# Attention and FP4 feed-forward on eight cores: output projection kept in transposed layout, rstd folded into the quantisation scale, norms of three chunks on ScalarE, six runs instead of eight

## The chip, the cores and the metric

One Trainium2 chip, eight cores. Every core runs the same program on its own rows; there is no traffic between cores. The metric is device time in microseconds (us) of the slowest core. TensorE is called PE, VectorE DVE, ScalarE ACT, GpSimd POOL, SyncE SP.

## What is computed

A layer norm, causal attention with 16 heads of width 8 over 2048 tokens of width 128, a residual, a second layer norm and a feed-forward of inner width 352 whose inputs and weights go through blockwise FP4 rounding (blocks of 16). All inputs are float32.

```python
def fp4_quant_dequant(x):                       # blocks of 16 along the last dim
    scale = jnp.maximum(jnp.max(jnp.abs(xb), axis=-1, keepdims=True) / 6.0, 1e-12)
    idx = jnp.searchsorted(_MID, jnp.abs(xb / scale))
    return _GRID[idx] * jnp.sign(xb) * scale

x = L0_attn_x                                   # (1, 2048, 128)
a = layernorm(x)
q, k, v = a @ Wq.T, *split(a @ Wkv.T)           # 16 heads of 8
sim = causal_mask(q * 8 ** -0.5 @ k.T)
e = jnp.exp(sim - max(sim))
x = x + (e @ v / (sum(e) + 1e-8)) @ Wo.T
f = fp4(layernorm(x))
h = silu(f @ fp4(w_gate).T) * (f @ fp4(w_up).T)
return x + fp4(h) @ fp4(w_down).T
```

## The kernel before, in words

Each core owns every eighth token, 256 rows, and sees all keys in an order of its own (`x_keys`, four chunks of 512 tokens). Its queries are block "q"; the blocks are "q", 0, 1, 2, 3.

**Set-up of a block.** Load, `ln_stats` on DVE (L1042, L1045), `ln_rstd` on POOL (L858, L860), `ln_norm` on DVE (L1052), transposes on PE (L1220) and a copy by ACT (L967), the projection on PE (L1226, values L1230). Q and K are then split into three bfloat16 parts whose sum is the float32 value: ACT casts part 1 (L952 or L942), DVE subtracts it (`rest_1`, L719 or L724, into `qk_rest`), ACT casts part 2 (L946), DVE subtracts again (`part_3`, L728). For block 3 POOL does the two subtractions. The parts are spread by DMA (L814 on SP's queue, L882 on POOL's) over partitions of `QP` and `KP`, six rows a block, so that one bfloat16 product of 96 rows gives the float32 score.

**Scores.** A unit is a stretch of 32-row groups (16 queries x 2 heads in a row group) of one quad of heads. Per bank of 512 keys: four products (L1159), a mask product for the last 256 keys of a row group (L1164), and one reduction on DVE to the row maximum (L1024). After the last bank of a unit DVE takes the maximum (L1031), POOL splits it in parts (L895 to L901), PE transposes them (L1235) and ACT writes them into `QP` (L982), so that the maximum is subtracted inside the product that follows.

**Probabilities and values.** A run is a stretch of row groups of one quad: `RUNS`, eight of them, give ten units. Per 128 keys: the product again with keys on the partitions (L1180), exponential on ACT (L932) into a ring of 12 buffers, causal selection on POOL for diagonal tiles (L851), value products into one bank (L1207), which ACT empties at the end of a run (`acc`, L938).

**Output and feed-forward, per segment of 128 queries.** `out_T` transposes the sums (L1240), DVE adds 1e-8, takes the reciprocal and multiplies (L1071, L1073, L1077), `attn_T` transposes (L1244) and ACT copies (L987), `out_proj` (L1247), the residual (L1085), `f_stats` (L1089, L1091), `f_rstd` on POOL (L905, L907), `f_norm` (L1095), nine quantisation steps `quant` (L772 to L790) for each of two halves, `f_T` (L1251), `gate_up` (L1260; ACT L959; DVE L1105, L1108), nine steps on h, `h_T` (L1267), `down` (L1275, L1115), the store (L818). The weights go through the same nine steps (jobs "w" and "wd"). Segment 1 comes last.

**What sets the order.** A planner in the kernel (`make_orders`) lists every step with the engines it uses and a duration for each, and lays out one order an engine; the engines then run these orders word for word, each in order, and wait on semaphores. At a free engine it takes, among the steps that are ready within `PATIENCE` of the first, the one with the lowest `rank`. It also hands out seven PSUM banks; at most `BANK_SHARE` of them hold scores (3) and probability products (1). `WEIGHTS_BEHIND` says after which unit's maximum the weight quantisation may start.

```python
RUNS = [(0, 2, 3), (0, 2, 2), (0, 4, 1), (0, 4, 0), (2, 8, 2), (2, 8, 3), (4, 8, 0), (4, 8, 1)]
BANK_SHARE = {"score": 3, "prob": 1}
WEIGHTS_BEHIND = len(UNITS) - 1
POOL_JOBS = {"w": (8,), "wd": (), "x": (), "h": (6, 7, 8)}
```

## Time and profile before

| what | value |
|---|---|
| runs shown, median (lowest, highest) | 110.99 us (110.61 to 112.05) |
| profiled execution, its own time | 111.48 us |
| span of its slowest core (core 6) | 109.7 us |
| spans of the eight cores | 107.5 to 109.7 us |
| granted TensorE clock, per core | 0.984 to 1.000 |
| busy PE / DVE / ACT / POOL | 97.3 / 91.2 / 70.1 / 50.9 us |

The span runs from the first to the last instruction of a core; 1.8 us of the profiled time lie outside it. PE's busy time counts its warming products (L1129, 20.7 us) and overlapping ends of products. All times of day below are microseconds from the start of the span.

### The profile page before, as it was taken

The numbers are of one execution on the slowest core, as the hardware profiler recorded it, in microseconds if no ns is written. First come the engines' busy times: TensorE is split into PE (matmuls) and PEld (weight loads), VectorE is DVE, ScalarE is ACT, GpSimd is POOL, SyncE is SP. The second block draws the span as 40 slices with busy tenths as digits, with TensorE's granted clock in tenths as the row PEclk, the third lists the DMA queues.
The fourth block names the chain that finished last, engine by engine and source line by source line (L and its number), as shares of the span: only waits on it lengthen the run. The fifth ranks groups of instructions, "written<-read, shape, count | busy, mean of one in ns | idle before, by whom it ended". The sixth has DMA issues, their size and how long they took to land.

```text
span 109.7 us, 5480 instructions; the slowest of 8 cores (107.5 to 109.7 us)
## 1 busy us (share of the span) xinstructions
PE 97.3 (89%) x2315; PEld 76.3 (70%) x2315; DVE 91.2 (83%) x284; ACT 70.1 (64%) x160; POOL 50.9 (46%) x162
## 2 busy tenths in 40 slices
PE   2969999989978998699999999979899797929997
PEld 2958777757657774576776667868668565919896
DVE  4838999698999999999999999999957706994941
ACT  3970347937846967299998798969898773002220
POOL 7553659736968644501561144616662250209000
PEclk9999999999999999999999999999999999999999
DMA  1986085898630200000000000000000000000000
GB/s 22 256 254 197 3 215 160 254 269 215 182 106 0 54 9 6 0 6 0 6 0 6 6 0 6 6 6 6 6 0 6 6 0 0 6 0 0 6 24 24
DMA packets 4823, 6.38 MB, mean 58 GB/s; under 512 B 640, under 2 KB 3712, under 8 KB 4800
## 3 DMA queue, kind: packets, MB, share of 16 engines
q1 hardware_dynamic: 4032, 4.21, 14.1%
q0 software_dynamic: 480, 1.31, 4.2%
q10 hardware_dynamic: 288, 0.52, 2.0%
q8 instruction: 18, 0.29, 1.1%
q14 instruction: 5, 0.04, 0.1%
HBM read 1.98 MB, written 0.13 MB: 19 GB/s over the span
## 4 chain that ended last, share of the span: by engine, by line
DVE 49%; PE 35%; DMA 7%; issue 3%; ACT 3%; POOL 1%; SPq 0%; ACTq 0%
DVE part_max L1024 37%; DMA x_sb<-x_keys 7%; PE ps L1129 6%; PE ps L1207 5%; PE ps L1180 5%; PE ps L1226 4%; PE ps L1230 3%; PE ps L1260 2%; PE ps L1275 2%; DVE stats L1042 2%; PE ps L1220 1%; PE ps L1159 1%; DVE neg_max L1031 1%; ACT probs L932 1%; DVE xn L1052 1%
## 5 line engine op out<-in xcount | busy, mean ns | idle before, releaser
L932 ACT ACTIVATE probs<-ps 128x384 f32<-128x384 f32 (+6 forms) x104 | 42.8, 453 | 8.6 <-PE ps L1180 6.2
L1024 DVE TENSOR_REDUCE part_max<-ps 128x1 f32<-128x512 f32 (+2 forms) x74 | 44.2, 669 | 0.4 <-PE ps L1159 0.4
L1180 PE MATMUL ps<-QP,KP 128*32 128x256 bf16 (+11 forms) x704 | 34.8, 249 | 1.0 <-issue 0.7
L1159 PE MATMUL ps<-KP,QP 128*32 128x512 bf16 (+1 forms) x320 | 28.6, 360 | 1.1 <-DVE part_max L1024 0.6
L1207 PE MATMUL ps<-probs,V 128*9 128x128 f32 (+11 forms) x704 | 27.9, 248 | 0.6 <-POOL probs L851 0.6
L851 POOL TENSOR_SCALAR_AFFINE_SELECT probs<-probs 128x64 f32<-128x64 f32 (+1 forms) x72 | 18.6, 270 | 18.2 <-ACT probs L932 17.0
L1180 PEld LDWEIGHTS ps<-QP,KP 128*32 128x32 bf16 x704 | 18.6, 96 | 7.0 <-DVE part_max L1024 1.8
L1129 PE MATMUL ps<-ident_b 128*128 128x128 bf16 x298 | 20.7, 230 | 2.0 <-POOL ident_b L838 2.0
L1129 PEld LDWEIGHTS ps<-ident_b 128*128 128x128 bf16 x298 | 19.6, 104 | 2.7 <-POOL ident_b L838 2.0
L1207 PEld LDWEIGHTS ps<-probs,V 128*9 128x9 f32 x704 | 16.0, 90 | 3.7 <-POOL probs L851 0.9
L1159 PEld LDWEIGHTS ps<-KP,QP 128*32 128x32 bf16 x320 | 9.8, 95 | 4.3 <-DVE part_max L1024 1.2
L1164 PE MATMUL ps<-strip_mask,ident_b 128*32 128x256 bf16 x128 | 8.9, 272 | 0.0
L982 ACT CAST QP<-ps 3x512 bf16<-3x512 f32 (+1 forms) x10 | 4.9, 494 | 3.2 <-PE ps L1235 3.0
L895 POOL CAST neg_parts<-neg_max 128x4 bf16<-128x4 f32 (+1 forms) x10 | 2.3, 226 | 9.2 <-DVE neg_max L1031 9.2
L1226 PE MATMUL ps<-xn_T,wa 128*128 128x512 f32 (+1 forms) x10 | 5.1, 596 | 0.2
L1235 PE MATMUL ps<-ident_b,neg_parts 128*3 128x128 bf16 x32 | 3.4, 218 | 2.0 <-DVE part_max L1024 1.7
L860 POOL TENSOR_TENSOR rstd<-var_eps,minus_half 128x4 f32<-128x4 f32 (+1 forms) x5 | 5.0, 1002 | 0.4
L946 ACT CAST parts<-qk_rest 128x512 bf16<-128x512 f32 x5 | 3.1, 618 | 3.3 <-DVE qk_rest L719 2.3
L1230 PEld LDWEIGHTS ps<-wa,xn_T 128*128 128x128 f32 x32 | 4.2, 193 | 1.4 <-issue 1.4
L882 POOL DMA_DIRECT2D KP<-parts x8 | 4.5, 561 | 0.6 <-ACT parts L952 0.6
L1220 PE MATMUL ps<-ident,xn 128*128 128x128 f32 x18 | 3.6, 297 | 1.1 <-DVE xn L1052 1.1
L1052 DVE TENSOR_SCALAR xn<-x_sb,mean_var,rstd 128x128 f32<-128x128 f32 x16 | 4.5, 351 | 0.1
(106 smaller groups left out, 128.7 us busy)
## 6 DMA issues: line engine op xcount, KB each, us to landing
KP<-parts SPq DMA_DIRECT2D x16, 128.0 KB, 2.8
KP<-parts POOLq DMA_DIRECT2D x8, 128.0 KB, 2.9
x_sb<-x_keys SPq DMA_DIRECT2D x3, 256.0 KB, 7.7
QP<-parts SPq DMA_DIRECT2D x4, 128.0 KB, 2.6
...
```

The costliest lines, as they stand in the source:

```text
L851: nc.gpsimd.affine_select(out=newest, in_=newest, compare_op=ALU.is_ge, fill=0.0, base=CORES - 1, pattern=[[0, heads], [CORES, SUB]], chan ...
L860: nc.gpsimd.tensor_tensor(rstd[:, k, 0:t], var_eps[:, k, 0:t], minus_half[:, 0:t], ALU.pow).then_inc(rstd_done, 1)
L932: nc.scalar.activation(probs[:, i % P_RING, 0:n], ps[:, bank_of[step], 0:n], ACT.Exp).then_inc(prob_done, 1)
L1024: ins = nc.vector.tensor_reduce(maxima[:, slots[0]:slots[-1] + 1:slots[-1] - slots[0] or 1], pieces, AX_X, ALU.max)
L1052: nc.vector.tensor_scalar(xn[:, n, t], tokens[:, t], mean_var[:, n, t, 0:1], rstd[:, n, t:t + 1], ALU.subtract, ALU.mult).then_inc(xn_done, 1)
L1129: pe.matmul(ps[:, ACC_BANK, OWN:OWN + P], ident_b[:], ident_b[:], start=True, stop=True, skip_group_check=True)
L1159: mm = pe.matmul(ps[GROUP * h:GROUP * (h + 1), slot, col:col + w], QP[:, 2 * g + k, head, GROUP * r:GROUP * (r + 1)], KP[:, 2 * g + k, k0: ...
L1164: mm = pe.matmul(ps[GROUP * h:GROUP * (h + 1), slot, col - STRIP:col], ident_b[:, 0:GROUP], strip_mask[:], start=False, stop=True, skip_gr ...
L1180: mm = pe.matmul(tile[c:c + GROUP, k * w:(k + 1) * w], KP[:, pair, kt * P + c:kt * P + c + GROUP], QP[:, pair, :, subs.start * SUB:subs.st ...
L1207: mm = pe.matmul(ps[rows:rows + DH + 1, ACC_BANK, end - n:end], V1[:, kt, g * QUAD + h, :], probs[:, i % P_RING, h % heads * n:(h % heads ...
L1226: mm = pe.matmul(bank[:, 0:w], wq if a[0] == "q" else wk, xn_T[:, n, 0:w], start=True, stop=True)
L1230: mm = pe.matmul(bank[:, t * P:(t + 1) * P], xn_T[:, n, t * P:(t + 1) * P], wv, start=True, stop=True)
```

## The change

- **Split of Q and K on PE.** The projection stays in its bank. A cast writes part 1 (L715, on DVE or ACT by the list `CASTS_ON_VEC`), PE adds minus the identity times the part into the bank (L1233), the next cast gives part 2, and again part 3. `qk_rest` and the subtractions L719, L724 and L728 go. The query scale and the head layout move into a prepared weight `wq_heads` (two products L1253).
- **Norms.** `ln_norm` of chunks 0, 1 and 3 runs on ACT (L962) with a bias from DVE (L1075); chunk 2 and "q" stay on DVE.
- **Loads.** SP loads "q" and chunk 0, and chunks 1 to 3 once chunk 0 is there; the feed-forward weights follow the last spread. Wo comes by a load of its own, `w_out`, laid out over 4 x 32 rows with zeros.
- **Masks.** Two 256-wide strips in one bank get one mask product of 512 columns (L1181).
- **Runs.** Six runs and eight units.
- **Output.** `norm_out`: a product with `den_rows` (L1275) puts each head's denominator on that head's rows, DVE takes the reciprocal of that whole tile (L1093, 128 or 256 columns) and multiplies (L1095); `attn` stays transposed and feeds the projection, four accumulated products a segment (L1286). `attn_T` goes.
- **rstd.** `f_norm` subtracts the mean and divides by 6 without waiting for `f_rstd`; `f_rstd` enters at quantisation steps 1 and 3.
- **Planner.** Steps are ordered by the longest way to the end minus a bias instead of by `rank`; `BANK_SHARE` is 5 and 2; weights may be quantised two units earlier; POOL takes steps 6 to 8 of "wd", of x for segment 0 and of h for segment 0.

```diff
-RUNS = [(0, 2, 3), (0, 2, 2), (0, 4, 1), (0, 4, 0), (2, 8, 2), (2, 8, 3), (4, 8, 0), (4, 8, 1)]
+RUNS = [(0, 4, 1), (0, 4, 2), (0, 8, 0), (0, 8, 3), (4, 8, 1), (4, 8, 2)]
-SPLIT_ON_VEC = ("q", 0, 1, 2)
-WEIGHTS_BEHIND = len(UNITS) - 1
-POOL_JOBS = {"w": (8,), "wd": (), "x": (), "h": (6, 7, 8)}
-ACT_LOADS = (1,)
+CASTS_ON_VEC = (("q", 0), ("q", 2), (0, 0), (1, 0), (1, 2), (2, 0), (3, 1))
+NORM_ON_ACT = (0, 1, 3)
+WEIGHTS_BEHIND = len(UNITS) - 3
+POOL_JOBS = {"w": (), "wd": (6, 7, 8), "x": (6, 7, 8), "h": (6, 7, 8), "last h": ()}
-BANK_SHARE = {"score": 3, "prob": 1}
+BANK_SHARE = {"score": 5, "prob": 2}
...
+                    if c > 0:
+                        sp.wait_ge(x_loaded[0], 16)
                     sp.dma_start(x_sb[:, c], x_keys[c]).then_inc(x_loaded[c], 16)
...
+                elif kind in ("part_2", "part_3"):
+                    b, part = a[0], ("part_2", "part_3").index(kind)
+                    wait_cast(pe, b, part)
+                    pe.wait_ge(idents_ready, 2)
+                    pe.matmul(ps[:, bank_of["proj", b]], minus_ident_b[:], parts[:, block_no(b), part], start=False, stop=True,
+                              skip_group_check=True).then_inc(rest_filled, 1)
...
+                    for t in range(block_tiles(b)):
+                        nc.scalar.activation(xn[:, n, t], tokens[:, t], ACT.Identity, scale=rstd[:, n, t:t + 1],
+                                             bias=norm_bias[:, n, t:t + 1]).then_inc(xn_done["act"], 1)
...
-                        if diagonal:
-                            for h in range(QUAD):
-                                mm = pe.matmul(ps[GROUP * h:GROUP * (h + 1), slot, col - STRIP:col], ident_b[:, 0:GROUP],
-                                               strip_mask[:], start=False, stop=True, skip_group_check=True)
+                    masked = STRIP * sum(diagonal for *_, diagonal, _ in banks)
+                    if masked:
+                        for h in range(QUAD):
+                            mm = pe.matmul(ps[GROUP * h:GROUP * (h + 1), slot, col - masked:col], ident_b[:, 0:GROUP],
+                                           strip_mask[:, 0:masked], start=False, stop=True, skip_group_check=True)
...
-                    nc.vector.tensor_scalar(den[:, run, 0:n], heads[:, :, :, DH], DEN_EPS, None, ALU.add).then_inc(den_done, 1)
-                    vec.wait_ge(den_done, out_no[step] + 1)
-                    nc.vector.reciprocal(rden[:, run, 0:n], den[:, run, 0:n]).then_inc(rden_done, 1)
+                    nc.vector.reciprocal(rden[:, g, cols], ps[:, bank_of[step], 0:n]).then_inc(rden_done, 1)
                     vec.wait_ge(rden_done, out_no[step] + 1)
+                    nc.vector.tensor_tensor(attn[:, g, cols], acc_sb[:, g, cols], rden[:, g, cols],
+                                            ALU.mult).then_inc(shared_drained["vec"], 1)
...
-                    vec.wait_ge(f_rstd_done, m + 1)
-                    nc.vector.tensor_scalar(fx[:, m], x1[:, m], f_mean_var[:, m, 0:1], f_rstd[:, m:m + 1],
+                    vec.wait_ge(f_means_done, m + 1)
+                    nc.vector.tensor_scalar(fx[:, m], x1[:, m], f_mean_var[:, m, 0:1], 1.0 / 6.0,
                                             ALU.subtract, ALU.mult).then_inc(f_norm_done, 1)
```

**Where instructions move.** First DVE, from the statistics of the last chunks to the first score reductions. `xn` is the normed input, `parts` the bfloat16 parts, `part_max` the row maxima. Before:

```order
20 L1042 BN_STATS stats<-x_sb 128x6 x4
21 L1045 BN_AGGR mean_var<-stats 128x2 x4
22 L719 TENSOR_TENSOR qk_rest<-ps,parts 128x512
23 L1052 TENSOR_SCALAR xn<-x_sb,mean_var,rstd 128x128 x4
24 L728 TENSOR_TENSOR parts<-qk_rest,parts 128x512
25 L719 TENSOR_TENSOR qk_rest<-ps,parts 128x512
26 L728 TENSOR_TENSOR parts<-qk_rest,parts 128x512
27 L1052 TENSOR_SCALAR xn<-x_sb,mean_var,rstd 128x128 x4
28 L719 TENSOR_TENSOR qk_rest<-ps,parts 128x512
29 L1024 TENSOR_REDUCE part_max<-ps 128x1 x2
```

Of the change, same engine and place:

```order
22 L1059 BN_STATS stats<-x_sb 128x6 x4
23 L1062 BN_AGGR mean_var<-stats 128x2 x4
24 L1069 TENSOR_SCALAR xn<-x_sb,mean_var,rstd 128x128 x4
25 L715 CAST parts<-ps 128x512
26 L1075 SCALAR_TENSOR_TENSOR norm_bias<-mean_var,rstd 128x4
27 L715 CAST parts<-ps 128x512 x2
28 L1041 TENSOR_REDUCE part_max<-ps 128x1 x6
29 L715 CAST parts<-ps 128x512
30 L1041 TENSOR_REDUCE part_max<-ps 128x1
```

The subtractions are gone, one norm of four tiles is left instead of two, and six score reductions stand in a row behind the set-up.

Second DVE, at the last units. `wgu_in` and `wd_in` are the weights, `q_scale`, `q_a` and `q_m` work tiles of the quantisation. Before, all of it stands behind the last maximum (L1031):

```order
57 L1024 TENSOR_REDUCE part_max<-ps 128x1 x12
58 L1024 TENSOR_REDUCE part_max<-ps 128x2
59 L1031 TENSOR_REDUCE neg_max<-part_max 128x4
60 L772 TENSOR_REDUCE q_scale<-wgu_in 128x22 x2
61 L774 TENSOR_SCALAR q_scale<-q_scale 128x22 x2
62 L776 RECIPROCAL q_scale<-q_scale 128x22 x2
63 L779 SCALAR_TENSOR_TENSOR q_a<-wgu_in,q_scale 128x352 x2
```

Of the change, the end of it:

```order
72 L1041 TENSOR_REDUCE part_max<-ps 128x1 x6
73 L803 TENSOR_TENSOR wgu_in<-q_a,q_scale 128x352
74 L1041 TENSOR_REDUCE part_max<-ps 128x2
75 L1048 TENSOR_REDUCE neg_max<-part_max 128x4
76 L1093 RECIPROCAL rden<-ps 128x256
77 L1095 TENSOR_TENSOR attn<-acc_sb,rden 128x256
78 L1093 RECIPROCAL rden<-ps 128x128
79 L1095 TENSOR_TENSOR attn<-acc_sb,rden 128x128
80 L1093 RECIPROCAL rden<-ps 128x128
81 L1095 TENSOR_TENSOR attn<-acc_sb,rden 128x128
82 L1093 RECIPROCAL rden<-ps 128x256
83 L1095 TENSOR_TENSOR attn<-acc_sb,rden 128x256
```

The gate and up weights are quantised between the reductions of the last two units, and four runs are normalised in one go right behind the last maximum.

Third POOL, at the end of the attention. Before:

```order
91 L851 AFFINE_SELECT probs<-probs 128x64
92 L790 TENSOR_TENSOR wgu_in<-q_a,q_scale 128x352 x2
93 L851 AFFINE_SELECT probs<-probs 128x4x16 x7
94 L851 AFFINE_SELECT probs<-probs 128x64
95 L905 TENSOR_SCALAR f_var_eps<-f_mean_var 128x1
96 L907 TENSOR_TENSOR f_rstd<-f_var_eps,minus_half 128x1
97 L851 AFFINE_SELECT probs<-probs 128x4x16 x7
98 L851 AFFINE_SELECT probs<-probs 128x64
```

Of the change:

```order
80 L799 TENSOR_TENSOR q_a<-q_a,q_m 128x352
81 L801 TENSOR_TENSOR q_a<-q_a,q_m 128x352
82 L803 TENSOR_TENSOR wd_in<-q_a,q_scale 128x352
83 L870 AFFINE_SELECT probs<-probs 128x4x16 x2
84 L927 TENSOR_SCALAR f_var_eps<-f_mean_var 128x1
85 L929 TENSOR_TENSOR f_rstd<-f_var_eps,minus_half 128x1
86 L932 TENSOR_SCALAR f_rstd<-f_rstd 128x1
87 L870 AFFINE_SELECT probs<-probs 128x4x16 x5
88 L870 AFFINE_SELECT probs<-probs 128x64
89 L799 TENSOR_TENSOR q_a<-q_a,q_m 128x64 x2
90 L801 TENSOR_TENSOR q_a<-q_a,q_m 128x64 x2
91 L803 TENSOR_TENSOR fx<-q_a,q_scale 128x64 x2
```

Three steps on the down weights stand ahead of the selections of the last run, and six steps on x of segment 0 behind them.

## Rows read from the trace of the kernel before

**Rows 1.** The page: its head, part 1, part 4 (chain by engine).
```profile
span 109.7 us, 5480 instructions; the slowest of 8 cores (107.5 to 109.7 us)
...
PE 97.3 (89%) x2315; PEld 76.3 (70%) x2315; DVE 91.2 (83%) x284; ACT 70.1 (64%) x160; POOL 50.9 (46%) x162
...
DVE 49%; PE 35%; DMA 7%; issue 3%; ACT 3%; POOL 1%; SPq 0%; ACTq 0%
```

**Rows 2.** Busy time by stretch: from:to, length, then busy us of each engine.
```profile
54.20:62.20 8.00, 8.00 (x256) 5.74 (x248) 7.94 (x15) 6.68 (x18) 2.74 (x13) 1.00 0.01 4
62.20:70.20 8.00, 7.95 (x260) 5.76 (x260) 7.97 (x15) 7.46 (x18) 3.96 (x18) 1.00 0.01 4
...
73.60:90.30 16.70, 15.21 (x508) 11.91 (x507) 11.02 (x50) 14.18 (x35) 8.00 (x20) 1.00 0.02 4
```

**Rows 3.** DVE's timeline, set-up: start, length, engine, line, what, idle before.
```profile
5.01 0.49 DVE L1042 BATCH_NORM_STATS2 stats<-x_q 128x6 f32<-128x128 f32 x2
...
8.57 0.87 DVE L1042 BATCH_NORM_STATS2 stats<-x_sb 128x6 f32<-128x128 f32 x4 [0.92 <-DMA x_sb<-x_keys]
...
18.75 0.69 DVE L728 TENSOR_TENSOR parts<-qk_rest,parts 128x512 bf16<-128x512 f32 x1
...
23.47 1.02 DVE L1024 TENSOR_REDUCE part_max<-ps 128x1 f32<-128x512 f32 x2
```

**Rows 4.** PE's timeline, the first scores.
```profile
22.55 0.40 PE L1159 MATMUL ps<-KP,QP 128*32 128x512 bf16 x4 [0.34 <-DMA KP<-parts]
```

**Rows 5.** The chain of waits in order of time: start, length, what.
```profile
24.19 0.22 PE ps L1159 x4
24.41 0.11 PE ps L1164 x4
...
54.39 7.78 DVE part_max L1024 x13
...
75.09 0.22 PE ps L1207 x8
75.31 0.22 PE ps L1180 x8
```

**Rows 6.** Groups by line and shape, DVE: xcount | busy, mean ns.
```profile
L1052 DVE TENSOR_SCALAR xn<-x_sb,mean_var,rstd 128x128 f32<-128x128 f32 x16 | 4.5, 351 | 0.1
...
L776 DVE RECIPROCAL q_scale<-q_scale 128x22 f32<-128x22 f32 x3 | 0.7, 261 | 0.0
...
L776 DVE RECIPROCAL q_scale<-q_scale 128x4 f32<-128x4 f32 x4 | 0.6, 178 | 0.0
```

**Rows 7.** DVE's timeline behind the last score, and the tail.
```profile
70.18 0.17 DVE L1031 TENSOR_REDUCE neg_max<-part_max 128x4 f32<-128x16 f32 x1
70.27 0.94 DVE L772 TENSOR_REDUCE q_scale<-wgu_in 128x22 f32<-128x352 f32 x2
...
75.30 0.51 DVE L772 TENSOR_REDUCE q_scale<-wd_in 128x22 f32<-128x352 f32 x1
...
93.32 0.29 DVE L1085 TENSOR_TENSOR x<-ps,x_q 128x128 f32<-128x128 f32 x1
...
96.06 0.29 DVE L774 TENSOR_SCALAR q_scale<-q_scale 128x4 f32<-128x4 f32 x2
...
101.95 0.34 DVE L772 TENSOR_REDUCE q_scale<-hg 128x11 f32<-128x176 f32 x1
...
105.18 0.34 DVE L790 TENSOR_TENSOR hg<-q_a,q_scale 128x176 f32<-128x176 f32 x1
```

**Rows 8.** POOL's timeline, last two stretches.
```profile
75.03 1.74 POOL L790 TENSOR_TENSOR wgu_in<-q_a,q_scale 128x352 f32<-128x352 f32 x2 [3.20 <-DVE q_a L788]
...
83.63 0.58 POOL L907 TENSOR_TENSOR f_rstd<-f_var_eps,minus_half 128x1 f32<-128x1 f32 x1
...
88.65 1.35 POOL L851 TENSOR_SCALAR_AFFINE_SELECT probs<-probs 128x64 f32<-128x64 f32 x5 [0.68 <-ACT probs L932]
```

**Rows 9.** ACT's timeline, the last runs.
```profile
71.99 0.58 ACT L982 CAST QP<-ps 3x512 bf16<-3x512 f32 x1 [0.22 <-PE ps L1235]
...
83.16 2.78 ACT L932 ACTIVATE probs<-ps 128x512 f32<-128x512 f32 x5 [0.33 <-PE ps L1180]
...
90.35 0.27 ACT L938 COPY acc_sb<-ps 128x128 f32<-128x128 f32 x1 [0.25 <-PE ps L1207]
```

456 lines of the change are left out of this document (243 added, 213 removed).

## The prediction

> **What bounds the kernel now.** I read the page first: the chain that ended last is DVE for 49% and PE for 35% of a span of 109.7 us, and both are busy for over four fifths of it [rows 1]. Then the busy times by stretch and DVE's and PE's timelines, which cut the run in four stages. In the first, up to 23.47, blocks are set up; chunk 0 is only looked at from 8.57 on, after an idle wait for its load, its third part is written at 19.44, and the first score products start at 22.55 after waiting for a spread [rows 3, 4]. In the second, from 23.47 to the last maximum at 70.18, DVE reduces scores without a pause: 13 reductions take 7.78 us, 0.598 each, and DVE is busy 7.94 and 7.97 of 8.00 us [rows 2, 5, 7]. PE is in flight all that time too, ACT over four fifths of it [rows 2]. In the third, to 90.3, scores are done and two whole runs of probabilities and values remain; PE and ACT carry it while DVE has slack (PE busy 15.2, ACT 14.2, DVE 11.0 of 16.7) [rows 2]. It ends when ACT empties the last sums at 90.35 [rows 9]. The fourth is a serial tail of 19.4 us. What a shift of work is worth depends on the stage that it leaves and the one that it enters.
>
> **Stage 1, up to the first reduction.** The load of chunk 0 no longer shares the engines of the DMA with three more chunks and the feed-forward weights. The queries' block, issued in front, was used at 5.01 [rows 3]; I take chunk 0 as there by about 5.2, so DVE's own queue decides: memsets and denominator preparation to 5.4, statistics of "q" to 6.15, two scalings of Wq (0.4), then chunk 0 at 6.55 instead of 8.57. From there I walk the new orders with the old durations. Statistics end at 7.75; POOL has rstd by 9.2, the bias is at 9.35, ACT norms four tiles by 10.4 (no row shows that form; 0.27 each from the copies of 128 columns, bounds 0.2 and 0.35 [rows 6, 9]). The projection ends at 12.5, DVE casts part 1 at 13.4 to 14.0, PE subtracts, ACT casts part 2 by 15.2 and part 3 by 16.9. Before, part 3 was there at 19.44 and scores began 3.1 later [rows 3, 4], so the spread would be in at 20.0. But PE's order now puts the transposes of chunk 3 ahead of the first score; they need ACT's norm of chunk 3, which needs the bias behind rstd of POOL at 18.4, so ACT ends at 19.4, the transposes at 20.4, one more subtraction at 20.65. First reduction 21.2: **2.3 us earlier** than 23.47. Both ends: no gain at all if those waits run one into another, 3.0 if the spread alone decides.
>
> **Stage 2, to the last maximum.** DVE has 72 reductions instead of 74: 72 x 0.598 = 43.1. Seven maxima ahead of the last, 0.17 each, 1.2 [rows 7]. One cast of a part, 0.6. And now the two gate and up jobs lie in this stage, at a price read where they ran alone: 70.27 to 75.30 for steps 0 to 7, 5.0 us [rows 7], plus two of step 8, of which one ahead of the last maximum (0.5), and some 0.5 for the pipeline starts that pairs shared: 6.0. Sum 50.9 against 46.7 (23.47 to 70.18): **4.2 later**, last maximum at 72.1. This takes the removed subtractions and norms at nothing more than stage 1 already counted: twelve norms of 0.35 us [rows 6] and seven subtractions leave DVE ahead of the first reduction, where waits, not DVE, decide.
>
> Does PE follow? Four score products take 0.22, a mask 0.11, eight probability products 0.22, eight value products of 128 columns 0.22 [rows 5]. Between the products that transpose the sixth and the seventh maximum the new order has 13 score banks and masks (3.2), probabilities of 9,024 columns for ACT (3.8 at 0.22 per 512), value products (3.8) and the transposes (0.2): 11.0 us, against 11.1 that DVE needs. Between the seventh and the eighth it is 9.5 against 10.9. That is 94% over 21.9 us; in the three dense stretches before (45.7 to 70.2) the same sum gives 23.2 of 24.5, 95%, and DVE never waited. ACT needs 11.2 and 8.3 by 0.545 per 512 columns [rows 9]. So I add nothing, but there is no cover left: this is the stage where the forecast can break. One mask product for two strips streams as many columns; it saves 32 issues and no time.
>
> **Stage 3, to the last value product.** Before it lasts from 70.18 to 90.3, 20.1 us, with two runs to do. Now one run and the end of another remain. From the last maximum POOL, PE and ACT need 2.3 us to have it in `QP` (70.18 to 72.5) [rows 7, 9], which gives 74.4 for PE's first product of the last run. ACT has three narrow ones left (0.7) and then nine of 0.545, so the ninth ends at 80.1, and the bank limit holds PE's tenth to that. PE then has 6.7 us in its order: four output projections (0.9), the gate and up transposes (1.0), one `den_rows` product, the rest of the probabilities (1.1), the value products (2.8), three more projections (0.7); at 0.22 per pair of passes it ends the value products at 86.1.
>
> POOL is what comes in later. DVE's four normalisations after the last maximum hold two reciprocals of 256 columns and two of 128. No row shows one so wide. The reciprocal of 22 columns takes 261 ns and that of 4 takes 178, 4.6 ns a column, where other operations of DVE gain about 1 ns a column (0.351 for 128) [rows 6]. So 128 columns are 0.75 and 256 are 1.34 us from above, and 0.35 and 0.5 from below; from start to start I take 0.6 and 1.1, nearer to the upper end, since the reciprocal's own rows give it. The eight instructions are then 5.0 us, to 77.2; the rest of the gate and up step and six steps of the down weights end at 80.1. POOL's three steps on 352 columns take 0.87 each [rows 8] to 82.8, and only then come the selections of the last run, whose first input was ready at 80.1. Two selections (0.27 each), `f_rstd` with its new third instruction (1.3), six more selections: the last at 86.3. So the last value product ends at 86.6: stage 3 takes 14.5 and is **5.6 shorter**.
>
> On the reciprocal the rows say a cost that grows with columns. The Trainium skill, "VectorE: DVE Perf Modes", in its walkthrough of the pipeline ("First, the fixed hardware budget"), says that reciprocal is an iterative divide with a repeat count of 8. By the 0.96 GHz of that page's specifications this would be an estimated 8.3 ns a column; the trace's slope is 4.6, so the trace does not confirm the count but has the same direction. By the rule the four normalisations would be 2.8 us longer.
>
> **Stage 4, the tail.** Before, 90.3 to 109.7. What gets shorter: the copy and transpose of `attn_T`, and `f_norm` no longer waits for POOL's power (the residual at 93.32, `f_norm` at 95.42). What takes its place: the reciprocal of 128 columns; six POOL steps on x of segment 0 (64 columns, 0.33 each from the 176 column form and the small ones, 1.9 in all) behind the last selection, to 88.2; and on PE the transposes of x segment 0 and of the down weights ahead of the last projection, to 89.2. The normalised sums are ready at 88.3, so the residual starts at 89.5 against 93.32, and not at 88.6. Then DVE: statistics, `f_norm` and two maxima to 91.4; four instructions of the gate of segment 0 (1.45), which before filled the wait for rstd; steps 1 to 8 of x, 2.05 as in 96.06 to 98.1 [rows 7]; to 94.95. Transposes, projection and tanh need 1.97 as before, but six paired steps on h of segment 0 keep DVE to 97.3; gate 1.6; steps on h of segment 1 from 98.9, 3.7 as before (101.8 to 105.52 [rows 7]), to 102.6; and 4.2 from there to the end as before (105.5 to 109.7). End 106.8. The tail takes 20.2, **0.8 longer**: folding rstd moves a wait, it does not remove one, because the work that filled it now stands in its place.
>
> **Sum.** 109.7 - 2.3 + 4.2 - 5.6 + 0.8 = 106.8, that is 2.9 us less. The profiled time was 111.48 for 109.7; the median of the runs shown is 110.99, 0.5 lower. 110.99 - 2.9 = 108.1; I say 108.0.
>
> **The rivals.**
> - *More comes out.* For it: reciprocals near their lower bound would end the down weights 2 us sooner, POOL would be free when the last run's probabilities come, the value products would end at about 85.5 and the transposes on PE no longer hold the projection. Start of scores at 20.5. Together 2.3 us less: 105.7. Against it: the slope of the reciprocal [rows 6] and an ACT order that holds PE to 80.1 anyway. Chance 0.17.
> - *Reciprocals cost more than I take, and POOL's queue passes it on.* Each microsecond on DVE between 72.1 and 77.2 delays the down weights, the selections behind them and the last value products by one, since PE is only 0.5 ahead. If a column costs half as much again as measured [rows 6], 6.9 ns for each of 768 columns, 1.8 us come on top: 109.8, no measurable change. Against it: the slope there is taken from 18 columns and fixed parts may hide in it. Chance 0.17. By the Trainium skill's rule above ("VectorE: DVE Perf Modes") the same queue would give 110.8.
> - *The start gives nothing.* Chunk 0 lands late, or bias, rstd and casts on three engines wait in turn; the first reduction stays at 23.5: 110.3. For it: DVE's order has the bias of chunk 3 ahead of three casts. Chance 0.09.
> - *Slower: PE becomes the bound.* In stage 2 PE has 20.5 us of products for 21.9. Before, in the last stretch with two kinds of products and waits on ACT and POOL (71.6 to 89.5), 15.1 us of such work took 17.9, 0.84. If the new stage 2 runs at 0.78, it takes 26.2, 4.3 more, and the 11 us behind it 1.6 more: 114. It decides from about 0.79 down; at 0.84 it costs 3. Against it: five score banks instead of three let PE run 3 us ahead. Chance 0.12.
>
> **How the numbers follow.** The forecast, 108.0, has 0.45, with a range of its own from 106.5 to 109.6. Some 0.07 of it lie above 108.8, where "faster by over 2%" ends (2% is about what a measurement of this kernel can tell from no change). Faster: 0.38 + 0.17 + 0.03 of the reciprocal and start cases = 0.58. Within 2%: 0.07 + 0.14 + 0.09 = 0.30. Slower: 0.12. The range takes in the first three rivals: 105.0 to 111.4.
>
> **What would show it.** First reduction near 21.2 and its wait on PE's transposes or a spread; DVE without idle time from there to a last maximum near 72; an ACT emptying of the last run near 86.6 after a wait on POOL's selections; the residual of segment 1 near 89.5; 17 us from there to the end; reciprocals of 128 columns at 0.6 to 0.75 us. The prediction is wrong if DVE waits for PE for more than 2 us between the sixth and the eighth maximum, or if the first reduction is not before 22.5.

## The result and the profile after

| | before | after |
|---|---|---|
| median of 4 runs, us | 111.41 (110.61 to 112.05) | 118.55 (118.36 to 119.40) |
| ratio | 1 | 1.061, 95% interval 1.049 to 1.073 |
| profiled execution, us | 111.48 | 118.54 |
| span of its slowest core, us | 109.7 | 116.6 |
| busy PE, DVE, ACT, POOL, us | 97.3, 91.2, 70.1, 50.9 | 102.4, 92.5, 69.3, 53.9 |

The change makes the kernel 6% slower. The forecast was 108.0, so there are 10.5 us to explain. In a few executions of any of these kernels the cores of one die run at a lower granted clock and take some per cent longer; such runs stay out of the ratios. First the page of the kernel after: head, part 1, the clock in 40 slices, and the chain that ended last, by engine and by line.

```profile
span 116.6 us, 5162 instructions; the slowest of 8 cores (113.1 to 116.6 us)
...
PE 102.4 (88%) x2162; PEld 80.1 (69%) x2166; DVE 92.5 (79%) x255; ACT 69.3 (59%) x155; POOL 53.9 (46%) x174
...
PEclk9999999999999999999999999999589999558999
...
PE 57%; DVE 30%; POOL 4%; ACT 4%; issue 4%; POOLq 0%; DVEq 0%
DVE part_max L1041 16%; PE ps L1145 16%; PE ps L1224 11%; PE ps L1197 10%; PE ps L1175 7%; DVE rden L1093 5%; PE ps L1300 2%; PE ps L1286 2%; ACT probs L954 2%; PE ps L1315 2%; DVE parts L715 2%; DVE attn L1095 1%; POOL KP L906 1%; ACT xn L962 1%; PE ps L1181 1%
```

Against [rows 1] the chain went from DVE (49%) to PE (57%), and 16% of it is line 1145, which computes nothing: these are the products that keep PE warm. PE's granted clock falls twice, where on the core that [rows 1] show it stood at full speed throughout. DVE's timeline gives the stages: the first reduction, the last maximum with the four normalisations behind it, the residuals of both segments (L1101) and the last two sums.

```profile
22.11 3.68 DVE L1041 TENSOR_REDUCE part_max<-ps 128x1 f32<-128x512 f32 x6 [1.45 <-PE ps L1181]
...
74.53 0.17 DVE L1048 TENSOR_REDUCE neg_max<-part_max 128x4 f32<-128x16 f32 x1
74.62 1.75 DVE L1093 RECIPROCAL rden<-ps 128x256 f32<-128x256 f32 x1
...
76.74 0.95 DVE L1093 RECIPROCAL rden<-ps 128x128 f32<-128x128 f32 x1
...
79.13 1.75 DVE L1093 RECIPROCAL rden<-ps 128x256 f32<-128x256 f32 x1
80.92 0.42 DVE L1095 TENSOR_TENSOR attn<-acc_sb,rden 128x256 f32<-128x256 f32 x1
...
87.53 0.29 DVE L1101 TENSOR_TENSOR x<-ps,x_q 128x128 f32<-128x128 f32 x1 [3.47 <-PE ps L1286]
...
95.20 0.29 DVE L1101 TENSOR_TENSOR x<-ps,x_q 128x128 f32<-128x128 f32 x1 [0.58 <-PE ps L1286]
...
112.22 0.29 DVE L1131 TENSOR_TENSOR y_sb<-ps,x 128x128 f32<-128x128 f32 x1 [2.28 <-PE ps L1315]
```

A reciprocal of 256 columns is 1.75 us and one of 128 is 0.95. The difference of the two, 0.794 us for 128 columns, is 6.2 ns a column. The four normalisations last from 74.62 to 81.3, 6.7 us. ACT empties the last sums at 92.37:

```profile
92.37 0.37 ACT L969 ACTIVATE acc_sb<-ps,den_eps 128x128 f32<-128x128 f32 x1 [1.71 <-PE ps L1224]
```

PE's timeline shows what hangs on them (the three waits in front), what is missing at 96 to 100, and what stands behind the last product that computes something (L1315).

```profile
76.88 0.24 PE L1197 MATMUL ps<-QP,KP 128*32 128x64 bf16 x8 [0.58 <-DVE attn L1095]
...
79.36 0.62 PE L1197 MATMUL ps<-QP,KP 128*32 128x256 bf16 x16 [1.06 <-DVE attn L1095]
81.40 0.40 PE L1197 MATMUL ps<-QP,KP 128*32 128x256 bf16 x8 [1.41 <-DVE attn L1095]
...
95.00 1.36 PE L1300 MATMUL ps<-wgu_T,fxq_T 128*128 128x176 f32 x8
100.27 0.45 PE L1291 MATMUL ps<-ident,fx 128*128 128x128 f32 x1 [3.91 <-DVE fx L803]
101.16 2.69 PE L1300 MATMUL ps<-wgu_T,fxq_T 128*128 128x176 f32 x8 [0.45 <-ACT fxq_T L1005]
103.64 3.86 PE L1145 MATMUL ps<-ident_b 128*128 128x128 bf16 x48
...
111.06 1.12 PE L1315 MATMUL ps<-wd_T,hq_T 88*128 88x128 f32 x8
112.02 4.35 PE L1145 MATMUL ps<-ident_b 128*128 128x128 bf16 x75
```

The eight gate and up products of segment 0 take 1.36 us at 95.00, the same eight of segment 1 take 2.69 at 101.16, and 75 idle products run until 116.37, 3.9 us after the last sum is ready (112.51). The busy time by stretch (from:to, length, busy PE, PEld, DVE, ACT, POOL, clock, DMA share, GB/s) shows why:

```profile
75.00:80.00 5.00, 3.15 (x93) 1.91 (x92) 4.90 (x7) 1.98 (x6) 1.66 (x7) 1.00 0.00 0
80.00:82.00 2.00, 0.60 (x20) 0.55 (x24) 1.97 (x4) 0.90 (x2) 0.00 (x0) 0.97 0.03 8
82.00:84.00 2.00, 2.00 (x48) 1.61 (x40) 1.83 (x6) 1.42 (x3) 0.00 (x0) 0.50 0.00 0
...
98.00:100.00 2.00, 0.00 (x0) 0.00 (x0) 2.00 (x16) 0.00 (x0) 0.00 (x0) 0.73 0.00 0
102.00:104.00 2.00, 2.00 (x11) 1.86 (x10) 0.91 (x4) 0.43 (x2) 1.85 (x4) 0.50 0.04 8
```

PE, whose clock was at its upper level of 2.4 GHz, is busy for 3.75 of 7 us from 75 to 82 and works at 1.2 GHz afterwards; it happens again behind the pause that starts at 96.36. The first fall comes on cores 0, 1, 2 and 6. Core 4 of the same execution, like 3, 5 and 7, keeps its clock there with the same three waits:

```profile
78.00:80.00 2.00, 0.58 (x24) 0.29 (x19) 1.97 (x3) 1.08 (x2) 0.00 (x0) 1.00 0.03 8
80.00:82.00 2.00, 2.00 (x92) 1.92 (x84) 1.86 (x6) 1.52 (x4) 0.00 (x0) 1.00 0.00 0
...
96.00:98.00 2.00, 0.62 (x2) 0.39 (x3) 2.00 (x14) 0.27 (x1) 0.00 (x0) 0.50 0.00 0
```

From the last maximum to the last emptying the four cores that keep their clock take 16.2 us, core 0 takes 17.8 and cores 1, 2 and 6 take 18.3 to 18.5. The second fall stands on all eight cores. The span of core 4 is 113.1.

### The profile page after: what moved, and what is told of

Read it like the earlier page. It is cut to its first block, busy times and chain, and to the rows that moved or that the text cites. A ratio compares the mean times of both kernels' runs of the same rounds, so it can differ in the third digit from the quotient of the medians.

```text
span 116.6 us, 5162 instructions; the slowest of 8 cores (113.1 to 116.6 us)
## 1 busy us (share of the span) xinstructions
PE 102.4 (88%) x2162; PEld 80.1 (69%) x2166; DVE 92.5 (79%) x255; ACT 69.3 (59%) x155; POOL 53.9 (46%) x174
## 3 DMA queue, kind: packets, MB, share of 16 engines
q1 hardware_dynamic: 3888, 4.34, 15.8%
## 4 chain that ended last, share of the span: by engine, by line
PE 57%; DVE 30%; POOL 4%; ACT 4%; issue 4%; POOLq 0%; DVEq 0%
DVE part_max L1041 16%; PE ps L1145 16%; PE ps L1224 11%; PE ps L1197 10%; PE ps L1175 7%; DVE rden L1093 5%; PE ps L1300 2%; PE ps L1286 2%; ACT probs L954 2%; PE ps L1315 2%; DVE parts L715 2%; DVE attn L1095 1%; POOL KP L906 1%; ACT xn L962 1%; PE ps L1181 1%
## 5 line engine op out<-in xcount | busy, mean ns | idle before, releaser
L1041 DVE TENSOR_REDUCE part_max<-ps 128x1 f32<-128x512 f32 (+1 forms) x72 | 44.8, 681 | 2.6 <-PE ps L1181 1.4
L954 ACT ACTIVATE probs<-ps 128x512 f32<-128x512 f32 (+9 forms) x96 | 38.4, 482 | 11.8 <-PE ps L1197 6.3
L1197 PE MATMUL ps<-QP,KP 128*32 128x256 bf16 (+15 forms) x640 | 31.5, 265 | 4.9 <-DVE attn L1095 3.1
L870 POOL TENSOR_SCALAR_AFFINE_SELECT probs<-probs 128x64 f32<-128x64 f32 (+1 forms) x80 | 19.5, 259 | 21.4 <-ACT probs L954 20.1
L1224 PE MATMUL ps<-probs,V 128*9 128x128 f32 (+15 forms) x640 | 27.4, 265 | 0.1
L1093 DVE RECIPROCAL rden<-ps 128x128 f32<-128x128 f32 (+1 forms) x6 | 7.3, 1217 | 1.6 <-PE ps L1275 1.6
L1000 ACT CAST QP<-ps 3x512 bf16<-3x512 f32 x8 | 4.6, 577 | 6.6 <-PE ps L1268 6.3
L1181 PE MATMUL ps<-strip_mask,ident_b 128*32 128x256 bf16 (+1 forms) x96 | 8.2, 308 | 0.0
L715 ACT CAST parts<-ps 128x512 bf16<-128x512 f32 x8 | 4.7, 587 | 1.9 <-PE ps L1233 1.6
L715 DVE CAST parts<-ps 128x512 bf16<-128x512 f32 x7 | 4.6, 682 | 1.3 <-PE ps L1257 1.3
L962 ACT ACTIVATE xn<-x_sb,norm_bias,rstd 128x128 f32<-128x128 f32 x12 | 4.9, 483 | 0.5 <-DVE norm_bias L1075 0.4
```

Of the source, the lines that this page charges most:

```text
L715: copy(parts[:, block_no(b), part], ps[:, bank_of["proj", b]]).then_inc(cast_done[kind][cast_engine(b, part)], 1)
L870: nc.gpsimd.affine_select(out=newest, in_=newest, compare_op=ALU.is_ge, fill=0.0, base=CORES - 1, pattern=[[0, heads], [CORES, SUB]], chan ...
L954: nc.scalar.activation(probs[:, i % P_RING, 0:n], ps[:, bank_of[step], 0:n], ACT.Exp).then_inc(prob_done, 1)
L962: nc.scalar.activation(xn[:, n, t], tokens[:, t], ACT.Identity, scale=rstd[:, n, t:t + 1], bias=norm_bias[:, n, t:t + 1]).then_inc(xn_done ...
L1041: ins = nc.vector.tensor_reduce(maxima[:, slots[0]:slots[-1] + 1:slots[-1] - slots[0] or 1], pieces, AX_X, ALU.max)
L1093: nc.vector.reciprocal(rden[:, g, cols], ps[:, bank_of[step], 0:n]).then_inc(rden_done, 1)
```

## The experiments

Sixteen kernels were run. All times are medians in us; the kernel before, run beside them, had 111.41 to 111.67. Unless an experiment says otherwise, it is the kernel after with one edit.

| experiment | time | ratio to before, 95% interval |
|---|---|---|
| e1 no trailing products | 116.11 | 1.040 (1.034 to 1.046) |
| e2 pause filled | 116.81 | none; too unsteady |
| e3 copy for reciprocal | 112.47 | 1.007 (1.004 to 1.010) |
| e4 e1, e2 and e3 | 107.98 | 0.969 (0.963 to 0.975) |
| e5 old output path | 115.08 | 1.036 (1.028 to 1.044) |
| e6 e1 and e2 | 113.62 | 1.022 (1.012 to 1.032) |
| e7 bank early | 117.29 | 1.051 (1.039 to 1.063) |
| e8 no load wait | 118.37 | 1.066 (1.055 to 1.076) |
| e9 e1, e2 and e7 | 112.76 | 1.011 (1.005 to 1.016) |
| e10 norms on VectorE | 117.96 | 1.059 (1.055 to 1.064) |
| e11 one strip per mask | 118.54 | 1.064 (1.057 to 1.072) |
| e12 true price, e1, e7 | 116.01 | 1.035 (1.029 to 1.042) |
| e13 30 start steps | 113.91 | 1.025 (1.020 to 1.030) |
| e14 e13 and e7 | 112.73 | 1.015 (1.010 to 1.020) |
| e15 old output path, second order | 114.07 | 1.026 (1.021 to 1.031) |
| e16 true price, e7, 30 start steps | 116.36 | 1.046 (1.041 to 1.052) |

### Warming products and reciprocals, each alone and together

e1 skips the warming products behind the last down product:

```diff
+            last_down = max(i for i, s in enumerate(orders["pe"]) if s[0] == "down")
-            for step in orders["pe"]:
+            for at, step in enumerate(orders["pe"]):
                 kind, *a = step
+                if kind == "warm" and at > last_down:
+                    continue
```

> The changed kernel without the 75 warming products that stand on PE behind the last down product. In its trace the last output tile is written at 112.5, and PE goes on with warming products until 116.4, past the store. Theory (three separate causes add up: wide reciprocals, a cold TensorE clock in the tail, trailing warming products): the span ends with the store, about 2.0 after the last tile as before the change, so 1.9 us less, 116.6 us. Rival (the store itself ends at 116.4, and the products lie beside it): no change, 118.5.

116.11, that is 2.4 less, more than the 1.9 expected. These products are never waited for; they only keep PE's program from ending.

e2 puts 51 of them into PE's long pause:

```diff
                     elif kind == "f_T":
+                        if a[0] == SEGS - 1:
+                            idle(51)
```

> The changed kernel with 51 more warming products ahead of the transpose of x of segment 1, where PE idled from 96.4 to 100.3 and the granted clock fell to half until 105. Theory: the clock stays at full level, the eight passes of gate and up take 1.4 instead of 2.7, the 48 warming products behind them 2.7 instead of 3.9; 3 us less, 115.5 us. Rival (the clock falls for another reason than PE's pause, power or the disturbed state of a die): it falls at the same place, 118.5.

116.81, from runs between 115.3 and 117.1: less than after, by how much stays loose here. With the trailing products gone in both, the filled pause is worth 2.5 (e1's 116.11 against e6's 113.62). PE's timeline of e2, in the tail:

```profile
97.11 3.01 PE L1145 MATMUL ps<-ident_b 128*128 128x128 bf16 x51
...
101.94 1.43 PE L1302 MATMUL ps<-wgu_T,fxq_T 128*128 128x176 f32 x8 [0.45 <-ACT fxq_T L1005]
```

The eight gate and up products are back at 1.43 us: with the pause filled the clock stays up.

e3 takes the division out: it copies the denominators where `reciprocal` stood, so that the sums are multiplied by them. Everything else has its place.

```diff
-                    nc.vector.reciprocal(rden[:, g, cols], ps[:, bank_of[step], 0:n]).then_inc(rden_done, 1)
+                    nc.vector.tensor_copy(rden[:, g, cols], ps[:, bank_of[step], 0:n]).then_inc(rden_done, 1)
```

> The changed kernel with each reciprocal of the denominators replaced by a copy of the same shape; the division by the softmax sum is so left out. Theory: wide reciprocals (0.95 us for 128 columns, 1.75 for 256) hold DVE and with it four banks that PE's probability products wait for; a copy takes about 0.3 and 0.43. The four behind the last maximum get 4 us shorter, PE's waits on attn (3.1 us) and the first fall of the clock at 82 go; 5 us less, 113.5 us. Rival (PE is the bound by its own work, and DVE would only have waited): at most 1 us, 117.5.

112.47, 6.1 less, more than expected. The copies are 0.41 and 0.28 us:

```profile
74.25 0.41 DVE L1093 COPY rden<-ps 128x256 f32<-128x256 f32 x1
...
75.07 0.28 DVE L1093 COPY rden<-ps 128x128 f32<-128x128 f32 x1
```

The four normalisations end 2.7 us after their start and not 6.7. PE's three waits on `attn` behind the last maximum are gone and so, on all eight cores, is the first fall of the clock; the second is there.

e4 has all three edits, and the division is left out in it too.

> The three edits together (no trailing warming products, 51 more ahead of the last x transpose, copies in place of the wide reciprocals; the division is left out). Theory of separate causes: the gains add, 1.9 + 3 + 5 us, 108.6 us, below the kernel before. Rival (one cause behind all, the others its consequences): no more than the largest alone, about 113.5.

107.98. The gains add (2.4, 1.7 and 6.1 apart, 10.6 together). That the time is also the forecast's 108.0 is luck, since the forecast had priced reciprocals and this kernel has none; its stages are compared further down. Its clock is 1.0 on seven cores and 0.998 on the eighth. e6 has only the two edits of the warming products, with reciprocals:

> Kernel after with both warming edits (the products behind the last down product dropped, 51 more ahead of the transpose of x of segment 1), reciprocals as they are; nothing of the computation left out. With all three edits it was 4.5 less than with the cheap reciprocals alone, so if the terms add: 118.5 - 4.5 = 114.0. If the clock's fall around 82 us takes part of it back: 115.5.

113.62, against an expected 114.0. So of the 10.5 us the warming products are 4.9 (118.55 to 113.62), and the reciprocals with what hangs on them 5.6 (113.62 to 107.98). The traces of e6 and e4 show where the 5.6 lie: from the last maximum to the last emptying e4 takes 12.5 us on all cores, e6 takes 16.2 on the four cores that keep their clock and 17.8 or 18.3 on the others, and from there to the residual of segment 1 it is 2.2 against 2.8. So the division takes 3.7 and 0.7 on every core, and the fall of the clock up to 2.2 more on those that have it.

### Why the pause is empty: e13

The planner can choose among warming steps of three names, 64 `start`, 26 `x` and 26 `h`. PE's code reads, before the change as after:

```
WARM_STEPS = [(where, i) for where, count in (("start", 64), ("x", 26), ("h", 26)) for i in range(count)]
...
                elif kind == "warm":
                    if a[0] != "start" or not values_seen:
                        idle(WARM_STEP)
```

A `start` step does nothing once a value product was seen. In the order of the kernel before 20 steps called `start`, which do nothing, and then 17 called x stand ahead of the transpose of x of segment 1: 51 products. In that of after the same place holds 27 steps called `start` and none called x, because fewer of the 64 had been used up before. The plan counts them as work; the engine idles. The 25 h steps that were left over stand behind the last down product: 75 products. Before had 27 products there, and they were over at 108.9, ahead of the end of its span at 109.7. e13 changes one number, and all other work keeps its order:

```diff
-WARM_STEPS = [(where, i) for where, count in (("start", 64), ("x", 26), ("h", 26)) for i in range(count)]
+WARM_STEPS = [(where, i) for where, count in (("start", 30), ("x", 26), ("h", 26)) for i in range(count)]
```

> Kernel after with 30 warming steps called start instead of 64. The order of all other work stays; the wait ahead of the transpose of x of segment 1 now holds 26 steps called x, which are executed, and behind the last down product two steps stand and not 25. If skipped steps are why the tail is idle and why 75 products outlast the store: the same as with the two warming edits by hand (113.6), 113.8. If the gap must hold exactly the 51 products of before: 26 steps of 3 are 78, 4.3 us against a wait of 3.9, so PE would be late by 0.5: 114.5. If the steps' names don't matter: 118.5.

113.91. PE's timeline and the stretches of e13:

```profile
95.95 4.52 PE L1145 MATMUL ps<-ident_b 128*128 128x128 bf16 x78
...
101.03 1.43 PE L1300 MATMUL ps<-wgu_T,fxq_T 128*128 128x176 f32 x8 [0.45 <-ACT fxq_T L1005]
```

```profile
82.00:84.00 2.00, 2.00 (x44) 1.58 (x40) 1.68 (x5) 1.46 (x3) 0.10 (x1) 0.50 0.00 0
...
98.00:100.00 2.00, 2.00 (x40) 2.00 (x38) 2.00 (x16) 0.00 (x0) 0.00 (x0) 1.00 0.00 0
```

One number in a table of steps is worth 4.6 us. The fall at 82 stays on this core, as the waits behind the reciprocals do.

### The bank that PE waits for: e7, e9, e14

The product with `den_rows` goes to a shared bank of PSUM, and a later product for probabilities gets that bank. The kernel gives it back when the multiplication has ended, though only the reciprocal reads it. e7 gives it back one instruction sooner:

```diff
-                    nc.vector.reciprocal(rden[:, g, cols], ps[:, bank_of[step], 0:n]).then_inc(rden_done, 1)
+                    nc.vector.reciprocal(rden[:, g, cols], ps[:, bank_of[step], 0:n]).then_inc(shared_drained["vec"], 1)
...
-                                            ALU.mult).then_inc(shared_drained["vec"], 1)
+                                            ALU.mult).then_inc(rden_done, 1)
```

> Kernel after, but the bank of den_rows is given back when the reciprocal has read it, not when the multiplication behind it has ended (that one never reads the bank). PE's probability products waited 3.1 us in three waits on that multiplication. If the held banks are the way by which DVE stops PE: each wait is shorter by the multiplication, 0.3 to 0.45 us, about 1.1 in all, and 117.3. If PE would have waited for something else then anyway: 118.5.

117.29, as the first theory has it. Three runs lie from 115.9 to 117.3 and one at 125.8, so the size rests on the pairs below. The three waits now name the reciprocal (`rden`) and are 0.21, 1.06 and 1.28:

```profile
76.96 0.23 PE L1197 MATMUL ps<-QP,KP 128*32 128x32 bf16 x8 [0.21 <-DVE rden L1093]
78.25 0.62 PE L1197 MATMUL ps<-QP,KP 128*32 128x256 bf16 x16 [1.06 <-DVE rden L1093]
80.15 0.40 PE L1197 MATMUL ps<-QP,KP 128*32 128x256 bf16 x8 [1.28 <-DVE rden L1093]
```

What PE waits for is that bank. Only 0.5 us of waiting left these three rows. The rest of the gain fits the clock, though no run shows it apart: on cores without the fall the stretch from the last maximum to the last emptying is 15.8 us in e7 and 16.2 in after, on cores with it 17.0 and 17.8 to 18.5, and from 82 to 84 the granted clock of core 2 is 0.89 in e7 and 0.50 in after.

> Kernel after with the bank of den_rows given back behind the reciprocal, no warming products behind the last down product, and 51 more ahead of the transpose of x of segment 1; the whole computation is done. Apart the first gave 1.2 and the two others together 4.9. If they add: 118.5 - 6.1 = 112.4, the same as the kernel before within its interval. If the earlier bank also keeps PE's clock up around 82 us (half clock there cost about 1): 111.4.

112.76; e6 without the early bank had 113.62, so it is worth 0.9 there. The same pair with 30 start steps:

> The same 30 steps, and the bank of den_rows given back when the reciprocal has read it. By e9, which has the same two gains from hand made edits: 112.8. If the clock's fall at 80 to 84 us is avoided: 112.0.

112.73 against 113.91: 1.2. These two are the fastest versions of the kernel after that do the whole computation, and both stay above the kernel before, by 1.1% and 1.5%.

### The parts that the prediction had priced in stages 1 and 2: e8, e10, e11

> Kernel after without SyncE's wait for chunk 0 before it issues the loads of the three other chunks, as before the change. If loading chunk 0 alone is what brought its statistics from 8.57 to 6.08 and the first reduction from 23.47 to 22.11: both go back, first reduction near 23.5 and 119.9. If the chain of norms, casts and spreads decides whatever the load does: statistics late, first reduction within 0.4 of 22.1, and 118.6.

```diff
-                    if c > 0:
-                        sp.wait_ge(x_loaded[0], 16)
```

118.37, and DVE looks at chunk 0 at 6.08, with the wait or without:

```profile
6.08 0.86 DVE L1057 BATCH_NORM_STATS2 stats<-x_sb 128x6 f32<-128x128 f32 x4
...
21.80 2.48 DVE L1039 TENSOR_REDUCE part_max<-ps 128x1 f32<-128x512 f32 x4 [1.31 <-PE ps L1179]
```

The wait for chunk 0 is not what brought its statistics forward from 8.57 [rows 3]. What is left of the change in the loading, the weights of the feed-forward part issued after the spreads, no load on ACT's queue, and the smaller first block of weights, was not tried apart.

e10 puts the norms of three chunks back on VectorE (`NORM_ON_ACT = ()`).

> Kernel after with the norms of chunks 0, 1 and 3 on VectorE again; the order behind stage 1 is the same. If the norms on VectorE come out of its idle time ahead of the first reduction (5.6 us in after) and each chunk's norm there takes 1.08 us for four tiles against 1.65 on ScalarE plus the bias: first reduction within 0.5 of 22.1, and 118.5. If VectorE's queue decides: three norms of 1.1 push it, first reduction about 24, and 120.5.

117.96, 0.6 below after, but not as its first theory says. The first reduction went to 25.37, 3.3 later, as VectorE's queue would have it, and the end did not follow. The profile says why:

```profile
25.37 3.07 DVE L1041 TENSOR_REDUCE part_max<-ps 128x1 f32<-128x512 f32 x5
...
99.02 0.29 DVE L1101 TENSOR_TENSOR x<-ps,x_q 128x128 f32<-128x128 f32 x1 [0.58 <-PE ps L1286]
```

```profile
100.01 2.34 PE L1145 MATMUL ps<-ident_b 128*128 128x128 bf16 x39
104.09 0.30 PE L1291 MATMUL ps<-ident,fx 128*128 128x128 f32 x1 [1.73 <-DVE fx L803]
...
114.00 1.00 PE L1145 MATMUL ps<-ident_b 128*128 128x128 bf16 x15
```

The residual of segment 1 is 3.8 later than in after, but the longer set-up used up more of the `start` steps, so 13 steps called x came to stand in the pause, and only 15 products behind the end. The pause is half filled, and the stretch from the residual to the end is 17.5 us and not 21.4. So by these positions the norms on ScalarE are worth some 3 us, and the plan's accident with the warming steps hid it; no run has the norms on VectorE with the warming steps repaired, so that worth is read off and not measured.

> Kernel after with one mask product per strip again (32 more products, as many columns). The prediction put this part at no time: 118.5, and VectorE's waits for score products as in after. If the issue of each product counts where PE is dense, 32 of 0.05 to 0.1 us come on top in stage 2: 120 to 121.

The edit issues one mask product per strip. 118.54: no time, as predicted.

### The order laid anew: e5, e12, e15, e16

e5 restores the output path of before (`out_T`, reciprocals of 4 to 8 columns, `attn_T`) in the kernel after and lets the planner lay a new order.

> The output path of the kernel before put back into the kernel after: the sums are turned so that tokens stand on partitions, the reciprocal is of 4 to 8 columns, attn is turned again and projected once; everything else of the change stays (runs, loading order, norms on ScalarE, rstd in the scale, masks), and the planner lays its order anew. Nothing of the computation is left out. If the wide reciprocals and the PE pauses and warming work behind them are the loss: 109.5, that is 9 below the kernel after and 1 to 2 below the kernel before. If the new order or the six runs are the loss and the reciprocal only stands where it shows: 115 or more.

115.08: the first theory misses, and the second has the number (115 or more), though stage 3 did what the first says. The row of ACT shows the last emptying, and those of DVE the residual of segment 1 and the last sum:

```profile
85.01 0.37 ACT L970 ACTIVATE acc_sb<-ps,den_eps 128x128 f32<-128x128 f32 x1 [0.59 <-PE ps L1230]
```

```profile
87.73 0.28 DVE L1107 TENSOR_TENSOR x<-ps,x_q 128x128 f32<-128x128 f32 x1
...
110.71 0.29 DVE L1137 TENSOR_TENSOR y_sb<-ps,x 128x128 f32<-128x128 f32 x1 [4.66 <-PE ps L1317]
```

The last sums are out at 85.0 against 92.4, and the residual of segment 1 stands at 87.73 against 95.20. All of that and more goes in the tail of 25.3 us: both segments' residuals come together (86.28 and 87.73), their steps on x and on h queue behind one another, 27 `start` steps stand empty in PE's pause, and the clock is 0.51 from 90 to 95. e15 uses other weights in the planner and 30 start steps.

> The old output path in the kernel after, as in e5, with 30 start steps, no steps of x and h on POOL, and other weights in the planner so that segment 0 has its residual and its gate before segment 1. Nothing of the computation is left out. If e5 lost only through its tail: value products by about 86, both residuals by 91, and 17 us behind: 109.5 to 110.5, below the kernel before. If the narrow path is no better whatever the order: 113 or more.

114.07, a miss for the first theory again, within the second's 113 or more: last maximum at 76.9 against 74.5 in after, last sums at 88.7, residual at 91.3, tail 20.7. So the narrow path lets the last sums out early in both orders, and in neither does the end follow. How much of that a good order would keep stays open, and with it whether the six runs and the new order cost something of their own.

e12 tells the planner what a normalisation takes, e16 adds the 30 start steps:

```diff
-        return ("pe", 0.05 + 0.22 * n), ("vec", 0.2 + 0.22 * n)
+        return ("pe", 0.05 + 0.22 * n), ("vec", 0.28 + 0.92 * n)
```

> The planner is told what the reciprocals were measured to take (0.28 + 0.92 us for each 128 columns and a multiplication) and lays its order anew; bank given back early and no warming products behind the last down product; the whole computation is done. Its order sets 32 and 15 groups of warming products where PE would wait in the tail and turns the gate and up weights after the last value product. If a planner with wrong prices is a part of the loss: 111.5 or less. If the reciprocals cost the same wherever they stand: 113.

> e12 (reciprocals priced as measured, bank early) with 30 start steps, all in the order of PE where it waits. e12 lost its clock from 92 to 103 us behind a wait where 15 and 4 steps called start stand and do nothing. If that was all of its loss: 4 less than its 116.0, 112. If its order is worse by itself: 114 or more.

116.01 and 116.36. e12 is above both of its theories and e16 in the second's range (114 or more): the true price helps nothing by itself, and 30 start steps do not repair the order that it gives. The new order turns the gate and up weights on PE behind the last value product, and two normalisations stand one behind the other at the end. PE's timeline of e16:

```profile
89.67 0.49 PE L1286 MATMUL ps<-wo_in,attn 128*128 128x128 f32 x2 [1.30 <-DVE attn L1095]
90.97 0.80 PE L1286 MATMUL ps<-wo_in,attn 128*128 128x128 f32 x2 [0.81 <-DVE attn L1095]
```

PE waits for both, its clock is 0.59 in the stretch 90 to 92 and 0.50 to 96, before the pause that the warming steps fill has begun.

## Why the prediction was wrong

It named 108.0, a range to 111.4, and gave "slower" 0.12, for PE becoming the bound of stage 2, which did not happen. Its steps, each against the trace of the slowest core (e4, which leaves the division out, beside it):

| us | forecast | after, core 0 | e4, core 4 |
|---|---|---|---|
| to the first reduction | 21.2 | 22.1 | 22.7 |
| to the last maximum | 50.9 | 52.4 | 51.8 |
| to the last emptying | 14.5 | 17.8 | 12.5 |
| to the residual of segment 1 | 2.9 | 2.8 | 2.2 |
| to the end | 17.3 | 21.4 | 16.9 |
| span | 106.8 | 116.6 | 106.0 |

**Stage 1, first reduction at 21.2: 22.11.** A gain of 1.4, not 2.3. The transposes of chunk 3 do hold the first score, as it said. Mis-sized was the norm on ScalarE, four tiles at 0.27 each: the row is 1.65 us for four, 0.41 each, above the upper bound of 0.35 that was taken, and POOL's rstd of chunk 3 was there at 18.93, not 18.4:

```profile
17.89 1.04 POOL L879 TENSOR_TENSOR rstd<-var_eps,minus_half 128x4 f32<-128x4 f32 x1
```

```profile
19.16 1.65 ACT L962 ACTIVATE xn<-x_sb,norm_bias,rstd 128x128 f32<-128x128 f32 x4
```

Of the reason given for the earlier chunk 0, that it no longer shares the DMA with three more chunks and the feed-forward weights, the part on the chunks fell with e8; the part on the weights was not tried. The statistics at 6.08 were even earlier than the 6.55 used. The 1.4 compares the slowest cores: over all eight the first reduction stands at 22.2 to 23.5 before and at 21.8 to 23.0 after, medians 22.3 and 22.0, so most cores gained less.

**Stage 2, 50.9 long: right on most cores, 1.5 short on the slowest.** It takes 51.0 to 51.2 on seven cores (21.86 to 72.86 on core 4) and 52.4 on core 0, where DVE waited for score products in two places:

```profile
39.09 1.89 DVE L1041 TENSOR_REDUCE part_max<-ps 128x1 f32<-128x512 f32 x3 [0.64 <-PE ps L1175]
...
54.38 0.69 DVE L1041 TENSOR_REDUCE part_max<-ps 128x1 f32<-128x512 f32 x1 [0.49 <-PE ps L1175]
```

PE did not become the bound: between the sixth maximum (52.19) and the eighth (74.53) DVE waits 0.49, where more than 2 was to be the sign. That stretch takes 22.3 us for the 20.5 of products that the rival counted, a ratio of 0.92, where the rival decides from 0.79 down. Two mask strips in one product saved nothing (e11).

**Stage 3, 14.5 long, last sums at 86.6: this step failed.** The last emptying by ACT starts at 92.37, 17.8 after the last maximum, and it waits for PE's value products, which themselves wait for nothing of POOL: the path by POOL's queue that gave the 86.6 is not the one that decides. First, the price: "0.6 and 1.1" for reciprocals of 128 and 256 columns, "nearer to the upper end", were 0.95 and 1.75, above that end (0.75 and 1.34). The slope of 4.6 ns a column, read between 4 and 22 columns, is 6.2 between 128 and 256. The four normalisations took 6.7 and not 5.0. What the prediction never looked for is second: `norm_out` holds a shared bank while DVE divides, PE's next probability products want that bank, and PE stands for 3.1 us in three waits on an engine that the prediction had called slack. Third, on four cores, the clock falls behind these waits and PE works at half speed, on core 0 through all of 82 to 84 and on cores 1, 2 and 6 through all of 78 to 84. On the four cores that keep their clock the stage takes 16.2, which is 1.7 over the forecast; on core 0 the clock adds another 1.7. The rival on the reciprocals had supposed 6.9 ns and 1.8 us on top: on the cores without the fall that is the right size, but by PE's wait for the bank and not by POOL's queue.

e4, with copies in place of the reciprocals, has its last sums at 86.91 and its residual of segment 1 at 89.07, close to the 86.6 and 89.5 of the prediction. That is luck: its last maximum is at 74.42 and not at 72.1, and its stage takes 12.5 and not 14.5, as a stage without the division should take less than one that had it priced.

The Trainium skill, "VectorE: DVE Perf Modes", section "First, the fixed hardware budget", has the reciprocal as an iterative divide with a repeat count of 8, which the prediction turned into an estimated 8.3 ns a column. The measured 6.2 ns lies between that and the slope of the small ones, 2.1 from the one and 1.6 from the other: the trace agrees with the direction and not with the size. The 110.8 that followed from it lacked the wait for the bank and the clock, as the forecast did.

**Stage 4, 17.3 from the residual to the end: this step failed too; it is right where PE's pause is filled.** After takes 21.4 (95.20 to 116.6). The prediction took over the length of before without asking whether the warming products of before, which keep PE's clock up in that pause on the slowest core, are still in their place. They are not. The fall costs PE 1.3 us at the gate and up products (2.69 for 1.43 with the pause filled) and 1.0 at the 48 warming products behind them (3.86, in e6 2.84), which stand ahead of the transposes of h, and the 75 left over hold the end: in the kernel before the span ends 2.3 after the last sum begins (107.45 to 109.7), in after 4.4 (112.22 to 116.6). That is 4.4 in all, against the 4.1 that the stretch is too long. With the pause filled e13 takes 17.2 (94.95 to 112.1) and e4 16.9 (89.07 to 106.0).

**"Folding rstd moves a wait":** the four gate instructions and the steps on x stand where it said they would; no experiment took the fold alone, so its worth is only argued.

**The sum.** The span is 9.8 over its forecast: 0.9 in stage 1, 1.5 in stage 2 on this core, 3.3 in stage 3, 4.1 in the tail. The other 0.7 of the 10.5 lie outside the span (1.9 us measured, 1.2 in the forecast). The gains of the experiments, 5.6 and 4.9, add up to 10.5 as well, but that is no proof that these were the only errors: e3 and e4 take out the whole division, of which the forecast had priced a part, and the forecast's stages 1 and 2 are too short by about as much on the slowest core. The two large misses have one reason: the durations of the new kernel's work were looked up, but not which of before's supports would go, a bank that was free and a clock that was up.
